# Attention rounds re-cut: short tile and the long tile's first keys, then the rest

## The diff under test

The short tile's units come ahead of the long tile's, and the first round takes three units instead of two. Where the short tile has two units (steps one to four of a pair) the first round has those and the long tile's first; where it has one, that and the long tile's first two. ScalarE's wait on the biased pieces follows the new order: the long exponential now waits for all five units, the short one for its own. The cut of the transposes and of the products with v (`CUT_GROUPS`) stays.

```diff
 ROUNDS = 2
 STEP_UNITS = 5
-CUT_UNITS = CUT_GROUPS = 2
+CUT_UNITS, CUT_GROUPS = 3, 2
...
-    units = [(kind, c) for kind in range(2) for c in range(len(score_units(query_tile(step, kind))))]
+    units = [(kind, c) for kind in (1, 0) for c in range(len(score_units(query_tile(step, kind))))]
     assert len(units) == STEP_UNITS
     return [(kind, c, STEP_UNITS * step + i) for i, (kind, c) in enumerate(units) if (i >= CUT_UNITS) == (r == 1)]
...
-                units = STEP_UNITS * step + (STEP_UNITS if kind else len(score_units(t)))
+                units = STEP_UNITS * step + (len(score_units(t)) if kind else STEP_UNITS)
```

## The computation

```python
q = q * cos + _rotate_half(q) * sin
k = k * cos + _rotate_half(k) * sin
...
scores = jnp.einsum('bhqd,bhkd->bhqk', q, k) / jnp.sqrt(jnp.float32(f))
...
scores = scores + alibi[None]
scores = jnp.where(causal == 0, -1000000000.0, scores)
weights = jax.nn.softmax(scores, axis=-1)
attn = jnp.einsum('bhqk,bhkd->bhqd', weights, v).transpose(0, 2, 1, 3)
...
x = _layernorm(x + _L0_attn_ref(x, L0_attn_w_qkv, L0_attn_b_qkv, L0_attn_w_out, L0_attn_b_out), axis=-1)
x = _layernorm(x + _L0_ffn_ref(x, ...), axis=-1)
```

## Baseline

| what | us |
|---|---|
| median time | 2629.46 |
| profiled execution, its span | 2631.2, 2629.3 |
| TensorE busy in the span | 2535.7 (96%) |
| VectorE, ScalarE busy | 1714.7 (65%), 1372.1 (52%) |
| 800 to 1,200 us: TensorE, VectorE, ScalarE busy of 400 | 396.58, 305.80, 269.86 |
| 500 to 1,900 us: TensorE waits for the spread inverse sums | 11.1, 34 times |
| a 512-key unit on TensorE (1,056.51 to 1,057.20 us) | 0.69 |
| a 256-key unit on TensorE (1,020.72 to 1,021.07 us) | 0.35 |

### One profiled run, no edit

One profiled execution on the slowest core, in us unless ns is written; L12 is line 12 of the kernel. 1 busy time (PEld: TensorE's weight loads), 2 busy tenths in 40 slices (PEclk: granted clock), 3 DMA queues, 4 the chain that ended last, 5 costly groups with the idle time before them and its releaser, 6 DMA issues. The chain is left out here.

```text
span 2629.3 us, 57161 instructions
## 1 busy us (share of the span) xinstructions
PE 2535.7 (96%) x22246; PEld 2152.7 (82%) x22246; DVE 1714.7 (65%) x4484; ACT 1372.1 (52%) x2448; POOL 700.6 (27%) x488
## 2 busy tenths in 40 slices
PE   8999599999999999999999999999599999999998
PEld 6888488888888888888888888888588888888887
DVE  8888677777777777777777777776431731723613
ACT  2100266666666666666666666666243443434432
POOL 5767624314404404413422431400000000000000
PEclk9999799999999999999999999999899999999999
DMA  6766512212212212221221220211444544445444
GB/s 205 216 208 202 195 34 88 86 32 90 84 39 82 86 66 63 76 71 58 87 86 34 88 86 32 90 36 34 183 175 146 183 170 159 177 161 203 142 147 150
DMA packets 144177, 298.73 MB, mean 114 GB/s; under 512 B 20132, under 2 KB 63524, under 8 KB 135976
## 3 DMA queue, kind: packets, MB, share of 16 engines
q1 hardware_dynamic: 130760, 276.78, 30.7%
q10 hardware_dynamic: 13152, 18.26, 2.7%
HBM read 198.50 MB, written 96.47 MB: 112 GB/s over the span
## 5 line engine op out<-in xcount | busy, mean ns | idle before, releaser
L789 ACT ACTIVATE long_pt<-ps_ring 128x512 f32<-128x512 f32 (+1 forms) x448 | 242.7, 573 | 463.8 <-PE ps_ring L930 462.8
L842 DVE CUSTOM_DVE_ANT_0 long_rows<-ps_ring,bias,row_min 128x512 f32<-128x512 f32 (+3 forms) x640 | 398.3, 668 | 83.2 <-PE ps_ring L919 83.2
L780 ACT ACTIVATE long_rows<-long_rows,row_min 128x1152 f32<-128x1152 f32 (+7 forms) x256 | 414.8, 1631 | 8.5 <-DVE row_min L842 8.5
L930 PE MATMUL ps_ring<-ident,long_rows 128*128 128x128 f32 x3200 | 413.2, 277 | 2.2 <-ACT long_rows L780 1.6
L963 PE MATMUL ps_v<-long_pt,v 128*64 128x128 f32 x6400 | 405.7, 277 | 0.0
L963 PEld LDWEIGHTS ps_v<-long_pt,v 128*64 128x64 f32 x6400 | 344.1, 137 | 73.6 <-issue 64.7
L930 PEld LDWEIGHTS ps_ring<-ident,long_rows 128*128 128x128 f32 x3200 | 344.1, 140 | 54.8 <-issue 53.0
L872 DVE COPY long_pt<-ps_ring 128x512 f32<-128x512 f32 (+1 forms) x448 | 258.8, 602 | 110.8 <-PE ps_ring L930 110.5
L919 PE MATMUL ps_ring<-k_hi,q_hi 64*128 64x512 f32 (+2 forms) x1280 | 262.7, 405 | 25.9 <-DVE k_lo L827 25.1
L750 POOL CAST piece_hi<-piece 128x512 fp32r<-128x512 f32 x48 | 29.5, 614 | 965.6 <-DVE lo_max L878 514.2
L842 DVE CUSTOM_DVE_ANT_0 long_rows<-ps_ring,bias 128x512 f32<-128x512 f32 x256 | 166.7, 688 | 148.6 <-PE ps_ring L919 148.6
(11 more groups left out here) (128 smaller groups left out, 4800.0 us busy)
## 6 DMA issues: line engine op xcount, KB each, us to landing
slab_hi<-slab_scratch SPq DMA_DIRECT2D x100, 512.0 KB, 3.6
slab_lo<-slab_scratch SPq DMA_DIRECT2D x100, 512.0 KB, 4.5
qk_scratch<-turned_qk SPq DMA_DIRECT2D x256, 64.0 KB, 2.2
qk_scratch<-turned_qk ACTq DMA_DIRECT2D x256, 64.0 KB, 2.3
v_scratch<-v_rows SPq DMA_DIRECT2D x16, 1024.0 KB, 4.7
v<-v_scratch SPq DMA_DIRECT2D x16, 1024.0 KB, 6.2
attn_scratch<-o_turned SPq DMA_DIRECT2D x256, 64.0 KB, 1.6
hb_lo<-attn_scratch SPq DMA_DIRECT2D x16, 1024.0 KB, 10.1
```

The costliest lines, as they stand in the source:

```text
L780: act.activation(r, r, ACT.Exp, bias=row_min[:, t, head, last:last + 1], scale=-1.0, accum_out=row_sum[:, kind, head:head + 1]).then_inc(e ...
L789: act.activation(pt[kind][:, head, k0:k0 + k, :], ps[:, bank(e), 0:k * P].rearrange("p (k c) -> p k c", k=k), ACT.Copy).then_inc(out_by_ac ...
L842: dve.tensor_tensor_reduce(rows_of(step, kind)[:, head, k0:k0 + w], ps[:, bank(("s", unit, head)), 0:w], bias[:, of_pair(step) % 2, head, ...
L930: last = pe.transpose(ps[:, bank(e), j * P:(j + 1) * P], rows_of(step, kind)[:, head, (k0 + j) * P:(k0 + j + 1) * P], ident[:])
```

## Expected

TensorE was taken to set the pace in the attention stage, so only waits could change: 2629.5 - 8.2 + 2 = 2623.3 us, predicted as 2623.5 us, between 2618 and 2630.

## Measured

New time over old: 0.9969, so close to no change.

The changed kernel takes 2621.23 us (median of 7 runs, 2619.93 to 2624.24), the kernel before 2629.93 us beside it (7 runs). The ratio of their times is 0.9969, with a 95% interval of 0.9957 to 0.998; the medians differ by 8.7 us.

What follows compares the result with a forecast made beforehand.

Steps and rivals of the forecast that it cites:

- The main cause: Long tile's first transposes, steps six to eight: hidden wait on the second head's exponential should go, gaining 8.2 us.
- Its size: Hidden wait removed in steps six to eight: 0.09 + 0.21 + 0.21 = 0.51 us per pair, 16 pairs, 8.2 us.
- The start-up term: Attention's first step: the long exponential must wait for all ten biased pieces instead of six, costing 2 us once.
- What was said to stay: The wait for inverse sums, from VectorE's chain behind the second-round transposes, should stay; no size given.
- The way to the other side: VectorE frees banks late; second-round scoring waits 0.66 us in two steps per pair: 21 us, 2650 us; slower chance 0.06.

## Looking back

### Why the prediction was right, and where a term was off

- **The main cause.** It was forecast that the gain would be a wait hidden in the long tile's first sixteen transposes of a step, for the second head's long exponential, which goes when the first round puts more scoring ahead of them. That is the cause. The changed kernel takes 2621.23 us against 2629.93; the old rounds with that exponential cut to at most 1,536 keys take 2620.59 us against 2630.68; both together take 2621.24 us. Measured from one transpose of the inverse sums to the next, steps six to eight of each pair of heads fall from 11.73, 12.16 and 12.43 us to 11.60, 11.95 and 12.22 in the changed kernel.
- **Its size.** It was put at 0.09, 0.21 and 0.21 us in those three steps, 8.2 us over 16 pairs. The steps measured 0.13, 0.21 and 0.21 us, 8.8 us. The sixth step's share was a little small: it was read off the group of transposes (2.06 less 1.97 us), and the time from step to step shows 0.04 us more, whose place no run isolates.
- **The start-up term failed.** The prediction added back 2 us once, because the first long exponential must wait for all five units. It started 2.57 us later relative to the first score matmul, and yet the first step's transpose of the inverse sums came 0.09 us earlier (15.14 against 15.23 us). The prediction left out that TensorE now has a third unit to score while it waits: its listed waits in that step fall from 1.40 to 0.86 us. With the new order but two units in the first round, the exponential starts just as late, TensorE waits 1.40 us for it, and that transpose comes after 16.44 us. So the delay is real, and the change fills it with work. This term is most of why the forecast total, 2623.5 us, lies 2.3 us above the measured time.
- **What was said to stay, stayed.** The wait for the inverse sums is 10.9 us after and 11.1 us before (500 to 1,900 us); the other steps of a pair moved by 0.02 us at most.
- **The way to the other side did not open.** It was feared that VectorE, with six pieces to bias before its first copies, would hold up the second round's scoring by 0.66 us in two steps of each pair. No scoring is listed as waiting for VectorE between 500 and 1,900 us after the change, and the two steps whose first round scores three full units, the fourth and the eighth (each scores ahead for the next), take 12.22 us each, against 12.23 and 12.43 before.
- **Units, not order.** With the old order and three units the kernel took 2621.52 us; with the new order and two units 2642.86 us, against 2630.68 before. What acts is how much TensorE work stands between the exponential's start and the transposes that need it. VectorE's balance is not the cause: with the old rounds, four pieces in the first and six in the second, the shorter exponential alone gives the whole gain.

That TensorE's busy time hid the wait shows in the transposes of the long rows: the same 3,200 instructions were busy 413.2 us before and 405.9 us after. In the profile they overlap, as sixteen records with a mean of 277 ns stand in 1.97 us. The Trainium skill says in "Perfetto Trace Analysis", section "Tensor Engine Instruction (MATMUL, LD_WEIGHTS)", that the profile's end of a matmul is computed from its size and not observed; the trace agrees, as the mean is 277 ns in both kernels while sixteen of them in the seventh step took 2.18 us before and 1.97 us after.

The long exponential took 1.90 us at 1,920 keys and 1.58 us at 1,536. The Trainium skill, "ScalarE: Activation LUTs", section "What ACT_TABLE_LOAD costs", gives about 280 ns and 0.833 ns an element for an activation with a pointer bias; an estimate from that page is 1.88 and 1.56 us, and the trace agrees within 0.02 us.

### What to carry to other kernels

When an engine looks busy without a gap, compare the same group of instructions across steps in which only its input's producer differs: sixteen equal transposes that take 1.97 us in one step and 2.18 us in another can be waiting, even if no wait is listed. Shortening the producer, as was done here, then shows whether they do. Such a wait is mended by putting independent work ahead of the consumer, and it needs no more than the size of the wait: here 0.35 us of scoring was enough against 0.13 and 0.21 us. Taking 0.35 us of scoring away from the sixth and seventh step cost 0.31 and 0.34 us there. So in this kernel the place to cut the rounds is set by the long exponential, not by an even split of the units.

### What the runs showed of the hardware that was not expected

A short wait of TensorE is listed short, here by the recorded tail of the matmuls before it. With the short tile first and two units in the first round, the sixth and seventh step lost 0.44 and 0.55 us against the changed kernel, and the trace lists 0.26 and 0.37 us: 0.18 us are missing each time. The rows give the same 0.18 us. Eight transposes are recorded as 1.09 us, but where sixteen run without a wait (1.97 us, the last eight 1.06 us) the second eight start about 0.91 us after the first, so the record of the first eight covers the first 0.18 us of any wait behind them. In the kernel before, the losses of 0.13 and 0.21 us were not listed at all. Small listed waits on the engine that bounds this kernel are therefore lower bounds; for a wait of this size the time from step to step is the measure.
